# Alternating PSUM banks for the row scores of odd steps, and a second low-rank term split in its bank

**Trace summary.** How to read it: one execution, slowest core, us unless ns; L and a number is a source line. 1 busy time by engine, 2 the same in 40 slices (tenths; PEclk the granted TensorE clock), 3 DMA queues, 4 the chain that set the end, 5 groups by cost and what they waited for, 6 DMA issues and landing times. The chain is left out here.

```text
span 1438.5 us, 25320 instructions
## 1 busy us (share of the span) xinstructions
PE 1314.6 (91%) x6528; PEld 891.3 (62%) x6528; DVE 959.8 (67%) x2303; ACT 699.1 (49%) x1178; POOL 728.9 (51%) x774
## 2 busy tenths in 40 slices
PE   6996999489999999999999999989999999999755
PEld 5775777256666666666666666656666666666433
DVE  6875778466776776777577677756776777666332
ACT  4554555254455555555455455545555555545310
POOL 1333222256556655656466655546656656655433
PEclk9998999699999999999999999999999999999866
DMA  5875111223333333323233233223333323322154
GB/s 180 263 243 175 58 61 60 83 81 93 92 90 95 102 90 102 98 81 95 87 101 90 85 107 100 88 74 98 97 93 97 102 84 91 99 77 74 48 163 160
DMA packets 108426, 149.59 MB, mean 104 GB/s; under 512 B 18880, under 2 KB 56896, under 8 KB 107136
## 3 DMA queue, kind: packets, MB, share of 16 engines
q1 hardware_dynamic: 107136, 143.80, 32.9%
q0 software_dynamic: 1152, 4.19, 0.8%
HBM read 109.40 MB, written 38.14 MB: 103 GB/s over the span
## 5 line engine op out<-in xcount | busy, mean ns | idle before, releaser
L1311 POOL TENSOR_TENSOR h<-h,scalar_rep 128x512 f32<-128x512 f32 (+1 forms) x128 | 165.3, 1291 | 401.1 <-DVE h L1127 346.2
L1206 ACT ACTIVATE prob<-score_ps 128x512 f32<-128x512 f32 x256 | 152.7, 597 | 361.7 <-PE score_ps L1404 359.9
L1066 DVE CUSTOM_DVE_ANT_0 max_ps<-max_ps,causal_bf 128x128 f32<-128x128 f32 (+3 forms) x419 | 213.0, 508 | 126.0 <-PE max_ps L1389 123.2
L84 PE MATMUL expert_gu<-x_hi,expert_w 128*128 128x512 f32 x384 | 188.9, 492 | 7.5 <-issue 7.5
L1271 POOL TENSOR_TENSOR eh_lo<-h,eh_hi 128x512 fp32r<-128x512 f32 (+1 forms) x128 | 161.1, 1279 | 16.6 <-ACT eh_hi L1162 13.6
L85 PE MATMUL expert_gu<-x_lo,expert_w 128*128 128x512 f32 x384 | 153.1, 399 | 0.0
L86 PE MATMUL expert_gu<-x_hi,expert_w 128*128 128x512 f32 x384 | 152.7, 398 | 0.0
L1389 PE MATMUL max_ps<-k_stack,q_stack 96*128 96x128 bf16 (+3 forms) x419 | 133.3, 318 | 19.6 <-DVE row_max L1066 15.1
L1389 PEld LDWEIGHTS max_ps<-k_stack,q_stack 96*128 96x128 bf16 x419 | 40.7, 97 | 149.5 <-DVE row_max L1066 83.6
L1404 PE MATMUL score_ps<-q_stack,k_stack 99*128 99x512 bf16 (+3 forms) x512 | 123.7, 302 | 6.3 <-ACT prob L1209 2.7
L84 PE MATMUL expert_out<-eh_hi,expert_w 128*128 128x512 f32 x256 | 110.7, 432 | 2.9 <-DVE eh_lo L1030 1.5
(11 more groups left out here) (188 smaller groups left out, 3134.0 us busy)
## 6 DMA issues: line engine op xcount, KB each, us to landing
soft_rep<-sw_scr SPq DMA_DIRECT2D x128, 128.0 KB
scalar_rep<-sw_scr SPq DMA_DIRECT2D x64, 256.0 KB, 3.5
qk_scr<-qk_split SPq DMA_DIRECT2D x64, 192.0 KB, 3.1
v_scr<-v_tok SPq DMA_DIRECT2D x8, 1024.0 KB, 4.0
v_stack<-v_scr SPq DMA_DIRECT2D x32, 256.0 KB, 3.1
y_scr<-low SPq DMA_DIRECT2D x32, 256.0 KB, 2.1
q_stack<-qk_scr SPq DMA_DIRECT2D x64, 96.0 KB
k_stack<-qk_scr SPq DMA_DIRECT2D x64, 96.0 KB
```

The costliest lines, as they stand in the source:

```text
L84: nc.tensor.matmul(out, w_hi, x_hi, start=start, stop=False)
L1066: nc.vector.tensor_tensor_reduce(out=bank[:, 0:wd], in0=bank[:, 0:wd], in1=g["causal_bf"][:, TT - wd:TT], scale=1.0, scalar=NEG, op0=ALU.a ...
L1206: nc.scalar.activation(o, s_ps[:], ACT.Exp, scale=SCALE).then_inc(exped, 1)
L1311: nc.gpsimd.tensor_tensor(h[c][rows], h[c][rows], srep[rows], ALU.mult).then_inc(scaled, 1)
```

**Old kernel.**

| what | value |
|---|---|
| time, median of 3 runs | 1431.32 us (1426.77 to 1435.57) |
| profiled execution: own time | 1440.22 us |
| profiled execution: span | 1438.5 us |
| TensorE matmuls (PE) busy | 1314.6 us, 91% |
| TensorE weight loads (PEld) busy | 891.3 us, 62% |
| VectorE (DVE) busy | 959.8 us, 67% |
| ScalarE (ACT) busy | 699.1 us, 49% |
| GpSimd (POOL) busy | 728.9 us, 51% |
| granted TensorE clock, mean | 0.965 |

**Task.**

```python
# attention, for each sequence and each of 16 heads of size 16
scores = einsum('bhtd,bhsd->bhts', q, k) * scale
probs = softmax(scores + causal, axis=-1)
y = einsum('bhts,bhsd->bhtd', probs, v)
out_attn = y @ Wo + bo

# every expert f, on all 4096 tokens, with per-token weights w = soft[:, f]
def _fused_linear(x, W, qa, qb, scale, w):
    out = x @ W.T
    a = einsum('th,krh->tkr', x, qa)          # the low-rank term
    b = einsum('tkr,khr->tkh', a, qb)
    mix = einsum('tkh,tk->th', b, w)
    return out + scale[None, :] * mix
gate = silu(_fused_linear(xe, gW, gqa, gqb, gs, w))
up = _fused_linear(xe, uW, uqa, uqb, us, w)
return _fused_linear(gate * up, dW, dqa, dqb, ds, w)   # its `a` is the second low-rank term
```

**Change tried.** In odd steps the row blocks at `L2` and `O1` move from `max_ps` to `y_ps`, so that from `x0b` on the blocks alternate between the two banks and only `x0b` waits for the maximum of the block just before. In step t = 3, where `y_ps` is taken until `x2a`, the blocks at `x1a` and `x1b` stay in `max_ps` and wait as before. Even steps stay as they are. The weighted second low-rank term is written back into `low_ps` and no longer into `h[1]`; ScalarE's rounding and VectorE's subtraction read it there; and TensorE's next use of `low_ps` waits for the subtraction, not for the weighting.

```diff
-        low2 = h[1]
@@ bank_of
         def bank_of(t, at):
-            if t == 3:
-
-                return (y_ps if at == "x2a" else ma_ps), (2 if at in ("x2a", "x2b") else 1)
             if t % 2 == 1:
-                return (y_ps if at in ("x1a", "x2a") else ma_ps), (2 if at in ("x1a", "x1b", "x2a", "x2b") else 1)
+                late = t == 3 and at in ("x1a", "x1b")
+                return (y_ps if at in ("x1a", "x2a", "L2", "O1") and not late else ma_ps), (1 if at == "x0b" or late else 2)
             return (s_ps if at == "x2a" else ma_ps), (2 if at in ("x2a", "x2b") else 1)
@@ VectorE
                 def weight2(n, s, between=None):
                     dve.wait_ge(low2_done, n + 1)
-                    nc.vector.tensor_tensor(low2[IRP:P], low_ps[IRP:P], wrep[s][IRP:P], ALU.mult).then_inc(weighted2, 1)
+                    nc.vector.tensor_tensor(low_ps[IRP:P], low_ps[IRP:P], wrep[s][IRP:P], ALU.mult).then_inc(weighted2, 1)
                     if between:
                         between("L2")
                     dve.wait_ge(low2_rounded, n + 1)
-                    nc.vector.tensor_tensor(h_lo[1][IRP:P], low2[IRP:P], h_hi[1][IRP:P].bitcast(F32), ALU.subtract).then_inc(low2_ready, 1)
+                    nc.vector.tensor_tensor(h_lo[1][IRP:P], low_ps[IRP:P], h_hi[1][IRP:P].bitcast(F32), ALU.subtract).then_inc(low2_ready, 1)
@@ ScalarE
                 def round_low2(n):
                     act.wait_ge(weighted2, n + 1)
-                    nc.scalar.activation(h_hi[1][IRP:P], low2[IRP:P], ACT.Copy).then_inc(low2_rounded, 1)
+                    nc.scalar.activation(h_hi[1][IRP:P], low_ps[IRP:P], ACT.Copy).then_inc(low2_rounded, 1)
@@ TensorE
                 def low_rank(n, t, ws):
                     pe.wait_ge(next_cat_in, 16 * n + 16)
                     reached(pe, gate_cat_in, 16 * n)
-                    reached(pe, weighted2, n - 1)
+                    reached(pe, low2_ready, n - 1)
```

**Predicted.** The prediction took TensorE's weight loads to bound the loop of steps. From 1431 us it took off 6 us, 0.2 us at O1 in each of 31 odd steps, and nothing for the rest: 1425 us, range 1417 to 1433 us.

**After the run.** The edit saved 1.1% of the run time.

| | before | after |
|---|---|---|
| time, median (4 runs each) | 1431.34 us (1426.77 to 1435.57) | 1413.73 us (1412.83 to 1416.68) |
| ratio, 95% interval | | 0.989 (0.987 to 0.992) |
| profiled execution: own time, span | 1440.22, 1438.5 us | 1414.28, 1412.6 us |
| mean granted TensorE clock | 0.965 | 0.974 |

Over the 25 runs of the kernel before in the experiments' session its median was 1428.27 us, so the gain is 14 to 18 us.

A forecast was written before the change was run, and what follows sets the result against it.

The forecast's parts named there:

- follow one another without a break except at attention's short matmuls: Loop of steps: TensorE's weight loads bound the kernel; stops released by a row maximum are together worth about 31 us.
- A stop shorter by 0.25 us at O1 in 31 odd steps, 0.2 us of it kept: O1 of odd steps: the load waited 0.53 us, 0.25 more than ordinary; 8 us over 31 steps, 6 us taken.
- such a giving back: Block x0b after O1: it still waits for O1's maximum, so 0.2 us a step was taken instead of 0.25.
- the maximum is long done: L2 and LR of odd steps: enough matmuls lie ahead that the row maximum is finished; no gain counted there.
- The second part moves little: Second low-rank term split in PSUM: the chain to low2_ready shortens by 0.03 us, while TensorE is not waiting there.
- The way to slower: VectorE at the end of odd steps: two PSUM operations 0.1 us longer each in 64 steps, up to 13 us, 1444 us.

**Why the prediction fell short.**

**The step that failed: TensorE's weight loads "follow one another without a break except at attention's short matmuls".** The prediction took all odd steps for alike, forecast 6 us from a wait shorter by 0.2 us in each, and came to 1425 us, range 1417 to 1433; measured were 1413.7 us. It put at nothing two breaks that the page of the kernel before shows, 7.5 us of idle time labelled "issue". They are the main cause: over half of the gain in the loop of steps, 7.7 of 14.8 us, comes from the loop's two back edges, the branches back to the start of its body.

A step makes row scores in eight blocks, each named after its place: x0b is the first, L2 the sixth, O1 the last. In the last step of the loop's body the row block at O1 was the last thing ahead of TensorE's branch, and it waited for VectorE's maximum of the block before. From that block's load to the first load behind the branch passed 4.0 and 4.3 us, of which TensorE's matmuls stood still 3.6 and 3.9 us; then TensorE ran some 5 us at a granted clock of 0.50. With the block in another bank the stop is 1.4 and 1.8 us and the clock stays at 1.00. Freeing that one block in the kernel before saved 7.8 us (1420.5 us beside 1428.3 us), and holding it in the changed kernel cost 7.2 us (1421.5 us beside 1414.3 us with the new banks alone). The loop's other intervals together stayed within 0.4 us in the first case and 0.1 us in the second. The shorter stops make up 4.3 of the 7.7 us; that the lower clock cost the rest was not tried apart.

Why a wait longer by only 0.24 to 0.28 us costs 2 us of stop: it moves the start of the instruction fetch. In six back edges the block was held (two each in the kernel before, in the kernel with the second part alone, and in the changed kernel with the block put back). There the 16 KB packet of instructions that comes ahead of the first load started 1.2 to 1.7 us after VectorE's maximum ended, and so behind the held block's load. In the six back edges without that wait (two each in the changed kernel, in the kernel with the new banks alone, and in the kernel before with the one block freed) the last wait ahead of the branch is the one for VectorE's addition of the first half of the output. The packet started 1.2 to 1.6 us after that addition ended, 0.9 to 1.3 us ahead of the block's load. In all twelve the first load came 2.6 to 3.4 us after the packet's start. So the same fetch starts earlier, and more of it is hidden behind matmuls that are already queued.

The Trainium skill, "Runtime: NRT & Kernel Launch", section "Instruction fetch mechanics", says that a taken branch to a target outside of what is held forces a fetch before execution goes on. The traces agree: the first load came 4.0 to 4.4 us after the held block's load in the six back edges that have the wait, and 4.2 to 4.7 us after the addition in the six without it (from 676.31 to 680.63 us in the changed kernel). The branch itself has no record in the trace, and that the queue's packets are TensorE's is read from their place ahead of its first load, twelve times out of twelve.

**A stop shorter by 0.25 us at O1 in 31 odd steps, 0.2 us of it kept: 6 us.** Outside the back edges the loop gained 7.1 us, near the 6 us forecast, but by luck: it is made of other parts. The 29 intervals with O1 of odd steps, back edges apart, gave 3.8 us at most (1.45 us behind t = 5, the rest 2.3 us), which is 0.13 us each and not 0.2. The sampled stop was one from t = 1, the kind that gives nearly nothing: that interval fell from 18.34 to 18.32 us. O1's stop fell from 0.53 to 0.26 us, and the turning of the row maxima (a transpose on TensorE, 1.9 us later), which also needs O1's maximum, moved from 0.07 to 0.29 us behind the block ahead of it: the time was given back. The prediction had named such a giving back, but at the block x0b and only 0.05 us of it.

**At L2 "the maximum is long done".** So the prediction gave its wait there no price. Wrong in t = 5, the step of the sixth sequence. There VectorE splits weights for 2.31 us ahead of two maxima, and TensorE stood 0.90 us before its load for L2 where 0.27 us is ordinary; with two banks it stands 0.34 us. The intervals that hold this place gave 3.3 us over seven experts; in t = 1, 3 and 7 the same kind of interval gave 0.05 us or less each. The prediction had looked at one odd step, and the odd steps are not alike.

**"The second part moves little."** Right. With the second low-rank term split in its bank and the old banks for the row blocks, the kernel took 1426.6 us beside 1428.3 us, ratio 0.9987 (0.9958 to 1.0016). ScalarE's rounding became 35 ns shorter, VectorE's weighting 14 ns longer, and the new banks without it reached 1414.3 us, the whole gain.

**The way to slower: two passes over PSUM could put 13 us on VectorE.** They did not: the two passes took 709 and 695 ns, beside 695 and 690 ns before, where the forecast's danger was 100 ns each.

**What to carry to other kernels.**

A wait can be worth more than its length where it is the last thing ahead of a loop's branch (here 0.24 to 0.28 us of it, passed twice, cost 7 to 8 us), so that stretch is read by itself: ask what the engine waits for last before it jumps, and move that wait earlier or away. Stops labelled "issue", even two in a run of 1400 us, belong in the sum, with the lower clock behind them. And where steps differ by what is woven into them, time each kind of step over the whole trace before multiplying the stop of one by their number.

**What was not expected of the hardware.**

- Stops of TensorE's matmuls of 3.6 us or more were followed by a fall of the granted clock to 0.50 in all six cases (0.50 over 686 to 691 us in the kernel before). Stops of 1.3 to 1.8 us left it at 1.00 in five of six cases. In the sixth, the first back edge of the kernel before with one block freed, a stop of 1.71 us was followed by a short fall (0.69 over 681 to 686 us), though one of 1.78 us in the changed kernel was not. So the length of the stop alone does not decide it; what else does is open.
- VectorE's split of 64x256 weights took 0.41 us at one place of a step and 2.27 to 2.31 us at another, at the same shape and operands. In the kernel before, GpSimd was idle over the shorter one of the first expert's t = 5 (371.46 to 371.87 us); over the longer one there (374.00 to 376.31 us) it was busy with a subtraction, four masks and the start of a weight split. Whether that holds VectorE up was not tried.
- The last stage took 92 to 96 us in five profiles and 105.7 us in one, with the same code; the runs of the kernel before spread over 1424 to 1439 us in one session.
